# Re-planned order of the feed-forward layers: groups of 2, 3, 3 tiles, 4.3 items a batch, and the convolution's taps made between other jobs

### What is the reference?

```python
x = x + attn_a(layernorm(x))      # polynomial attention, 16 heads
x = x + ffn(layernorm(x))         # shared expert + 6 of 16 experts a token
x = x + attn_b(layernorm(x))      # causal convolution along the tokens, then silu
x = x + ffn(layernorm(x))         # the same weights again
```

### What was edited?

The planner: POOL's pace is set to 4.3 items a batch, for scatters and gathers. The groups are 2, 3, 3 tiles in layer 1 and, as before, 3, 3, 2 in layer 2. All tiles of layer 2 get L items first (`GATE_FIRST`: 10 tiles, 40 L items), and the S items of tiles 8 to 11 then lie in `soon`, which is taken only in layer 1, or when no R item is thought ready, or when a coming statistics job needs the slot of a tile whose S items are not done (`hindered`). Norms of layer 1 wait also for those S items (`holder`, and a wait in `norm` on ScalarE). The taps become five parts of a VectorE job (`taps`) and two PE/ACT steps (`taps`, `taps2`), planned when group 0's table is out; they use PSUM bank 3, which `ranks` shares, and tile 4's choice waits for them in the plan. Their scratch moves from `acc[:, 2]` to `rows[:, 16:18]`, so SyncE's load of tile 2's rows needs no wait for them; the load of tile 1's rows goes ahead of the wait on `made`.

```diff
--- before.py
+++ after.py
@@ -766,7 +766,8 @@
     group = {q: g for g, tiles in enumerate(groups) for q in tiles}
     alias = {group[q] for q in range(4, NT)}
     COST = {"stat": (0.4, 0.45, 0.3), "choose": (0.4, 0.55), "table": (0.05,), "shift": (0.3,),
-            "rows": (0.45, 0.45, 0.45, 0.2), "lag": (0.55, 0.45, 0.45, 0.6, 0.4), "conv": (0.55,), "more": (0.55,)}
+            "rows": (0.45, 0.45, 0.45, 0.2), "lag": (0.55, 0.45, 0.45, 0.6, 0.4), "conv": (0.55,), "more": (0.55,),
+            "taps": (0.5, 0.4, 0.35, 0.45, 0.45), "taps2": (0.0,)}
     FIRST, SPLITS = -10, NX + 2
     items, start, at_dve, at_act, at_pe, pool, order = [], {}, {}, {}, {}, [], []
     jobs = [(FIRST + 1.0 + q, 0, q, ("stat", 0, q)) for q in range(3)]
@@ -790,21 +791,32 @@
     def allowed(job):
         kind = job[0]
         if kind == "stat":
+            if job[1] == 1 and not all(p in shared_at and landed.get(group[p], 1e9) <= t for p in holder(job[2])):
+                return False
             return sum(k[0] == "norm" and pos[k] < n for k in pos) > len(order) - 4
+        if kind == "choose" and job[1] == groups[1][-1]:
+            return ("taps2",) in pos and pos[("taps2",)] + 3 <= n
         if kind == "places":
             return job[1] == 0 or ("weights", job[1] - 1) in pos
         return True
 
     def free(q):
 
-        held = [p for p in (*range(4), *range(NT, q + NT)) if p % 5 == (q + NT) % 5][-1:]
-        return all(landed.get(group[p], 1e9) <= t for p in held)
+        return all(landed.get(group[p], 1e9) <= t and shared_at.get(p, 1e9) < n - 1 for p in holder(q))
+
+    def holder(q):
+
+        return [p for p in (*range(4), *range(NT, q + NT)) if p % 5 == (q + NT) % 5][-1:]
+
+    def hindered():
+
+        return any(j[3][:2] == ("stat", 1) and j[0] <= t + 2 and any(p not in shared_at for p in holder(j[3][2])) for j in jobs)
 
     def urgency(entry):
 
         _, rank, number, job = entry
         if job[:2] == ("stat", 0) and job[2] > len(start):
-            rank = 1.5
+            rank = 1.2
         return rank, number
 
     def finished(job):
@@ -833,6 +845,13 @@
             at_pe.setdefault(n + 1, []).append(("experts", g))
             add(t + 2, 1, "table", g)
             add(t, 1, "shift", g)
+        elif kind == "table" and key[0] == 0:
+            add(t, 1.2, "taps")
+        elif kind in ("taps", "taps2"):
+            at_pe.setdefault(n + 1, []).append((kind, 0))
+            at_act.setdefault(n + 1, []).append((kind,))
+            if kind == "taps":
+                add(t + 3, 0.5, "taps2")
         elif kind == "shift":
             at_act.setdefault(n + 1, []).append(("exp", key[0]))
             add(t + 3, 1, "weights", key[0])
@@ -875,7 +894,7 @@
                 item = ("L", q, 0) if q in gate_first else ("S", q, 0, 0)
                 if q in gate_first and q not in put_off:
                     soon.append(("S", q, 0, 0))
-            elif soon:
+            elif soon and (q <= NT or not (left and landed.get(left[0][1], 1e9) + 3 <= t) or hindered()):
                 item = soon.pop(0)
             elif left and landed.get(left[0][1], 1e9) + 3 <= t:
                 item = left.pop(0)
@@ -960,7 +979,7 @@
             if units and units[0][0] <= pool_t:
                 _, what, q, b = units.pop(0)
                 pool.append((what, q, b))
-                pool_t += 3.5
+                pool_t += 4.3
                 if (q, b) == (groups[group[q]][-1], B - 1):
                     landed[group[q]] = pool_t + 2
                 continue
@@ -996,13 +1015,13 @@
 
 
         TT = 2 * NT
-        GROUPS = [range(0, 3), range(3, 6), range(6, 8), range(8, 11), range(11, 14), range(14, 16)]
+        GROUPS = [range(0, 2), range(2, 5), range(5, 8), range(8, 11), range(11, 14), range(14, 16)]
         GROUP = {q: g for g, tiles in enumerate(GROUPS) for q in tiles}
         NBK = [(TOPK * B * P * len(tiles) + NX * (P - 1)) // P for tiles in GROUPS]
         WE = 2 * IH
 
         PUT_OFF = range(TT - 4, TT)
-        GATE_FIRST = (*GROUPS[0], *PUT_OFF)
+        GATE_FIRST = (*GROUPS[0], *range(NT, TT))
         items, START, at_dve, at_act, at_pe, POOL, ROOT, POS, SUMS_AT, FIRST, END = ffn_schedule(GROUPS, NBK, GATE_FIRST, PUT_OFF)
         NI = len(items)
         is_r = lambda n: items[n][0] == "R"
@@ -1073,7 +1092,7 @@
         kcol = sb("kcol", [P, LAGS, KE])
         lag = sb("lag", [P, 3, E])
         pick = lag[:].rearrange("p i e -> p (i e)")[:, 0:B * TOPK * NX].rearrange("p (b k e) -> p b k e", b=B, k=TOPK)
-        scratch = acc[:, 2].rearrange("p b e -> p (b e)")
+        scratch = rows[:, 16:18].rearrange("p b e -> p (b e)")
         taps_raw = scratch[:, 0:4 * KE * 16]
         tw = taps_raw.rearrange("p (s h n) -> p s h n", s=4, h=KE)
         tri = scratch[:, 256:256 + P]
...
@@ -1232,12 +1252,10 @@
                 sp.dma_start(ws[:, k * (WE + NX) + WE:(k + 1) * (WE + NX)], gate[:, k * NX:(k + 1) * NX]).then_inc(s_ws, 16)
             for i in range(2):
                 gate_up_rows(i)
+            load_rows(1)
             sp.wait_ge(s["made"], 7)
-            load_rows(1)
             for i in range(2):
                 down_rows(i)
-            sp.wait_ge(s["taps_d"], 1)
-            sp.wait_ge(s["taps_a"], 3)
             load_rows(2)
             early = 2
             SUMS = by_time(SUMS_AT)
@@ -1397,6 +1415,7 @@
 
                         for p in [p for p in (*range(4), *range(NT, q + NT)) if p % 5 == (q + NT) % 5][-1:]:
                             act.wait_ge(s_sc[GROUP[p]], SCATTERED[GROUP[p]])
+                            act.wait_ge(s["t"], XIX(S_LAST[p]) + 1)
                 for b in (2 * part, 2 * part + 1):
                     last = act.activation(to[:, b], of[:, b], ACT.Identity, scale=rstd[:, k % 4, b:b + 1], bias=bias[:, k % 4, b:b + 1])
                     last.then_inc(s["norm"], 1)
@@ -1404,6 +1423,10 @@
                     act.wait_ge(s["norm"], B * k + B)
                     act.activation(warm[:, 1:2], warm[:, 1:2], ACT.Copy).then_inc(s["xn"], 1)
 
+            def taps_out(r):
+                act.wait_ge(s["taps_p"], r + 1)
+                act.activation(taps[:, 2 * r:2 * r + 2], TAPS.rearrange("p (m e) -> p m e", e=E), ACT.Copy).then_inc(s["taps_a"], 1)
+
             def split(i):
                 act.wait_ge(s_stage[i % 4], LANDED[i])
                 to = w2_of(EXPERTS[i])
@@ -1413,12 +1436,9 @@
             act.wait_ge(s["taps_in"], 16)
             act.activation(tw[:, 0:2], tw[:, 0:2], ACT.Sigmoid).then_inc(s["taps_a"], 1)
             act.wait_ge(s["made"], 11)
+            act.activation(warm[:, 0:1], warm[:, 0:1], ACT.Silu)
             act.activation(before[:], tri, ACT.Copy).then_inc(s["taps_a"], 1)
             act.activation(ones[:], tri, ACT.Identity, scale=0.0, bias=1.0).then_inc(s["taps_a"], 1)
-            for r in range(2):
-                act.wait_ge(s["taps_p"], r + 1)
-                act.activation(taps[:, 2 * r:2 * r + 2], psum[:, r, :].rearrange("p (m e) -> p m e", e=E), ACT.Copy).then_inc(s["taps_a"], 1)
-            act.activation(warm[:, 0:1], warm[:, 0:1], ACT.Silu)
             done = 0
             for n in range(FIRST, END):
                 if 0 <= n < NI and full(n):
@@ -1435,6 +1455,8 @@
...
+                    elif what in ("taps", "taps2"):
+                        taps_out(what == "taps2")
@@ -1454,23 +1476,28 @@
                 link(ins)
                 dve.memset(pad[:], 0.0)
 
-            def tap_columns():
+            def tap_columns(part):
+
                 sd, sa, be, ga = (tw[:, i] for i in range(4))
-                dve.wait_ge(s["taps_a"], 1)
-                link(dve.tensor_tensor(sa, sd, sa, ALU.mult))
...
-                last.then_inc(s["taps_d"], 1)
+                if part == 0:
+                    dve.wait_ge(s["taps_a"], 1)
...
+                elif part < 3:
+                    for m in (2 * part - 2, 2 * part - 1):
+                        link(dve.reduce_sum(kcol[:, m], be, AX.X))
+                        if m < LAGS - 1:
+                            link(dve.tensor_tensor(be, be, sa, ALU.mult))
+                else:
+                    for m in (2 * part - 6, 2 * part - 5):
+                        for k in range(KE):
+                            last = dve.tensor_scalar(zd[:, m, k], ident[:], kcol[:, m, k:k + 1], None, ALU.mult)
+                    if part == 4:
+                        last.then_inc(s["taps_d"], 1)
...
...
-            tap_columns()
             done = 0
             for n in range(FIRST, END):
                 if 0 <= n - 2 < NI and full(n - 2):
...
-                    else:
+                    elif what == "taps":
+                        tap_columns(*key)
+                    elif what == "conv":
                         add_convolution(*key)
 
         @block.tensor
         def _(pe):
-            def taps_to_all():
-                pe.wait_ge(s["taps_d"], 1)
-                pe.wait_ge(s["taps_a"], 3)
-                for r in range(2):
```

(61 more changed lines are left out.)

### What does the profiler show before the change?

One profiled execution on the slowest core, in us unless ns is written; L12 is line 12 of the kernel. 1 busy time (PEld: TensorE's weight loads), 2 busy tenths in 40 slices (PEclk: granted clock), 3 DMA queues, 4 the chain that ended last, 5 costly groups with the idle time before them and its releaser, 6 DMA issues.

```text
span 2264.4 us, 43979 instructions
## 1 busy us (share of the span) xinstructions
PE 1991.5 (88%) x11798; PEld 1393.7 (62%) x11798; DVE 1420.7 (63%) x3810; ACT 1221.7 (54%) x3024; POOL 1453.3 (64%) x2052
## 2 busy tenths in 40 slices
PE   5878999999768999999999997899994597899896
PEld 4434544444336777777777776676773476676674
DVE  3758787777866874444787442687762263647656
ACT  2565666575746555555556554455652354454452
POOL 1435545354853888885870188898468588828647
PEclk8798989798977999999999999899997799899998
DMA  4296779644425546665654365566642465656533
GB/s 115 44 230 135 193 201 227 143 104 83 85 83 162 171 145 212 203 203 166 184 179 143 97 201 180 166 195 194 191 151 111 151 213 179 201 163 206 178 96 100
DMA packets 262467, 361.45 MB, mean 160 GB/s; under 512 B 51553, under 2 KB 226977, under 8 KB 261537
## 3 DMA queue, kind: packets, MB, share of 16 engines
q1 hardware_dynamic: 224608, 256.35, 40.6%
q0 software_dynamic: 36864, 100.71, 13.7%
q10 hardware_dynamic: 768, 1.57, 0.5%
HBM read 209.34 MB, written 180.22 MB: 172 GB/s over the span
## 4 chain that ended last, share of the span: by engine, by line
POOL 33%; PE 26%; issue 5%; DVE 3%; DMA 2%; ACT 1%; SPq 0%; POOLq 0%; ACTq 0%; DVEq 0%
POOL rows L1329 14%; PE ffn_psum L1751 14%; POOL spaced L1304 10%; POOL xs L1314 8%; PE ffn_psum L1780 7%; PE ffn_psum L1760 2%; PE ffn_psum L1719 2%; DMA xin<-xs 1%; DMA rows<-ys,idx 0%; POOL f_rstd L1292 0%; DMA ys<-yo 0%; PE ffn_psum L1732 0%; PE ffn_psum L1796 0%; PE ffn_psum L1794 0%; DVE al L1524 0%
## 5 line engine op out<-in xcount | busy, mean ns | idle before, releaser
L1751 PE MATMUL ffn_psum<-w,xt 128*128 (+1 forms) x2152 | 742.0, 468 | 10.9 <-issue 10.4
L1780 PE MATMUL ffn_psum<-wd,ah 128*128 (+1 forms) x1806 | 452.2, 319 | 64.0 <-DVE al L1524 63.4
L1329 POOL DMA_INDIRECT rows<-ys,idx x384 | 378.8, 986 | 168.8 <-DMA ys<-yo 108.6
L1751 PEld LDWEIGHTS ffn_psum<-w,xt 128*128 128x128 f32 x2152 | 371.0, 192 | 140.3 <-issue 28.0
L1355 ACT ACTIVATE sg<-ffn_psum 128x176 f32<-128x176 f32 x602 | 190.8, 317 | 463.8 <-PE ffn_psum L1751 462.9
L1524 DVE TENSOR_TENSOR al<-ffn_psum,ah 128x256 fp32r<-128x256 f32 x602 | 254.3, 422 | 238.5 <-ACT ah L1362 229.8
L470 DVE TENSOR_TENSOR a<-a 128x1024 f32<-128x1024 f32 (+2 forms) x304 | 329.7, 1110 | 91.2 <-ACT a L366 90.6
L1314 POOL DMA_INDIRECT xs<-xn,idx x288 | 288.2, 1001 | 128.2 <-DVE idx L1572 81.1
L1780 PEld LDWEIGHTS ffn_psum<-wd,ah 128*128 128x128 f32 x1806 | 305.4, 193 | 89.4 <-issue 57.2
L366 ACT ACTIVATE a<-attn_psum 128x1024 f32<-128x1024 f32 (+1 forms) x320 | 290.3, 942 | 123.3 <-PE attn_psum L690 122.5
L1304 POOL TENSOR_TENSOR spaced<-f_ident 128x128 f32<-128x128 f32 x768 | 333.8, 435 | 18.2
(11 more groups left out here) (193 smaller groups left out, 2652.0 us busy)
## 6 DMA issues: line engine op xcount, KB each, us to landing
xin<-xs SPq DMA_DIRECT2D x474, 128.0 KB
ys<-yo SPq DMA_DIRECT2D x474, 128.0 KB
acc<-x SPq DMA_DIRECT2D x24, 512.0 KB, 4.4
qt<-by_head SPq DMA_DIRECT2D x42, 256.0 KB, 8.9
kt<-by_head SPq DMA_DIRECT2D x42, 256.0 KB, 8.2
xs<-x SPq DMA_DIRECT2D x3, 2944.0 KB, 20.3
by_head<-sq SPq DMA_DIRECT2D x14, 512.0 KB, 6.1
by_head<-cs SPq DMA_DIRECT2D x14, 512.0 KB, 7.9
```

The source lines that it names most:

```text
L1329: pool.indirect_dma_start(rowset(q, b)[:, k, :], None, ys[g % 3][0:NBK[g] * P, :], bass.IndirectOffsetOnAxis(at, 0)).then_inc(s_rows[j % 4 ...
L1751: last = pe.matmul(GU(n)[:, 0:wide], x[:, k * P:(k + 1) * P], of(k), start=k == 0, stop=k == KE - 1)
L1780: last = pe.matmul(Y(m), a[:, part * P:part * P + P], of(i), start=opens and j == 0, stop=closes(n) and j == len(terms) - 1, skip_group_ch ...
```

### What were the times without the change?

| | |
|---|---|
| median of 3 runs | 2268.78 us (2267.69 to 2274.3) |
| the profiled execution, whole | 2266.18 us |
| its span, first to last instruction | 2264.4 us |
| TensorE's mean granted clock | 0.930 of 2.4 GHz |
| instructions | 43979 |
| chain that ended last | POOL 33%, PE 26%, issue 5%, DVE 3%, DMA 2% of the span |

### Faster or slower?

The edit saved 3.7% of the run time.

The changed kernel takes **2187.56 us** in the median of 4 runs (2185.92 to 2189.49), the kernel before 2271.54 (2267.69 to 2278.79): a ratio of **0.963**, interval 0.960 to 0.966, so 84 us or 3.7% faster. The profiled execution took 2188.05 us, its span is 2186.2. The forecast was 2190 (2150 to 2245).

A forecast was written before the change was run, and what follows sets the result against it. PE sets the pace at 2.21 us an item but stands in three gaps, the order being planned for a faster POOL. Terms -31 - 57 + 10 - 8 + 11 - 5 - 3 + 4 = -79 from 2266.2: 2187 profiled, 2190 median (2150 to 2245).

The forecast's parts named there:

- the walk: Feed-forward timed by measured rates, 2.21 us an item and 9.6 us a scatter batch, from R0 at 850 to R4.
- R4's cover of 19 us: Before R4, tile 11's shared items were to keep PE busy to 1708, beyond the scatter's end at 1689.
- a wait for `xin<-xs`: Sign in PE's waits: no piece over 20 us for scattered rows; 40 us or more would prove the prediction wrong.
- POOL's waits for `ys`: Sign in POOL's waits: these would grow from 108.6 to about 150 us, harmless.
- Waits of VectorE on gathers: -31: VectorE's list: at pace 4.3 sums come later, so gaps of 16.6 and 14.0 us go: -31.
- Groups: that costs PE nothing itself: Layer 1 regrouping: blocks change places, 474 in all as before, no PE cost; tile 2's delay is in the walk.
- The wait for group 4: -57: Before R4: planned pace and kept shared items of tiles 8 to 11 remove PE's 56.6 us wait: -57.
- the term of -8: PE's clock: three fewer rises from the lower level after gaps, -8 us, between 0 and -15.
- predicted -3: Feed-forward start: taps out of the way bring the first norm earlier, -3 us, between 0 and -6.
- I had them cost +4: Between 703 and 853: the moved taps' work on VectorE and PE comes back, +4 us, between 2 and 6.
- One gap stays: Rival, before R4: tile 13's logits 70 us late, R4 waits about 50 us, 2240 us; chance 0.15.
- the slower case: Rival, before R3: POOL gathers tile 5 before scattering tile 8, scatter starts 1471, total 2305 us; chance 0.11.

The follow-up runs named there:

- b_pace43: Kernel before with only POOL's planned pace set from 3.5 to 4.3 items a batch: 2247.5 us, ratio 0.991.
- a_pace35: Changed kernel with POOL's planned pace back at 3.5 items a batch: 2254.6 us, ratio 0.995 to the kernel before.
- a_tapsahead: Changed kernel with the taps made ahead of everything again, same order of items: 2191.5 us, ratio 0.965 to the kernel before.
- b_taps: Kernel before with only the taps moved between other jobs: 2267.6 us, ratio 0.9994.
- b_groups: Kernel before with only the groups 2, 3, 3 in layer 1: 2299.5 us, ratio 1.014.

### Why was the prediction right?

**The total and the walk.** The time lay 2 us from the forecast, and the walk by rates was close nearly everywhere:

| | predicted | measured |
|---|---|---|
| R0 starts (first table load) | 850 | 842.2 |
| gather of tile 2 | 1211 | 1203.4 |
| scatter of tile 8 | 1335 | 1332.0 |
| its group's scatter ends | 1450 | 1459 |
| fill ends, R3 starts | 1471 | 1485 |
| scatter of tile 11 | 1574 | 1595.9 |
| its group's scatter ends | 1689 | 1721 |
| PE begins to stand before R4 | 1708 | 1696 |
| last table load | 2085 | 2085.6 |

That it came so near is in part luck: some of its parts were off and came out even. The scatters of three tiles took 126 us, not 115: I took 9.6 us a batch from 72 transfers beside R items alone. Here three roots of POOL lie between them, 5.6 us, and 72 transfers and spacing operations are busy 107 us where those were 101:

```profile
L1332 POOL DMA_INDIRECT xs<-xn,idx x72 | 74.4, 1033 | 16.4 <-issue 11.7 <-DVE idx L1599 4.7
L1322 POOL TENSOR_TENSOR spaced<-f_ident 128x128 f32<-128x128 f32 x72 | 33.0, 458 | 2.0
```

And R4's cover of 19 us was not there: the planner had used tile 11's shared items ahead of R3. PE stood 28.9 us; the sum had 10 for all such waits. Against these 19 stand R0's start, 8 us earlier than the walk had it (2.8 of them by the attention), and R4 and R5, which by ScalarE's silus took 210 and 148 us where the rates give 213 and 157. R3 took 218 us without its wait, where the walk had 219. The walk also has no term that tells a plan of 4.3 from one of 4.1 or 4.5, and these took 26 and 17 us more.

Of its signs two failed: a wait for `xin<-xs` of 28.9 us, where none over 20 was to be left, and POOL's waits for `ys`, which fell from 108.6 to 94.0 us and did not grow to 150.

**The split was wrong.** The step that failed is the sum as a sum. "Waits of VectorE on gathers: -31" stood as a term of its own; alone, the pace took those waits away (63.4 to 7.8 us) and gave 21 us, because the wait before R4 grew from 57 to 106. "Groups: that costs PE nothing itself" is wrong: alone they cost 31 us, and undone in the changed kernel 50. "The wait for group 4: -57", put down to the pace and the fill, is 21 us for the pace alone, none of it ahead of R4, and 0 for the fill alone; undone, the fill costs 74. What the runs show in its place: R4 starts when the scatter of tiles 11 to 13 has landed, and that scatter starts when tile 13's logits are out. In each of these kernels POOL was ready first and stood for `idx`, the row numbers made from these logits: 9.4 us in the kernel before, 34.6 with the pace alone, 29.8 with the groups undone, 23.8 with the fill undone, and in the changed kernel

```profile
1595.91 1.02 POOL L1332 DMA_INDIRECT xs<-xn,idx  x1 [7.11 <-DVE idx L1599]
```

The chain that ended last runs there over PE from 1204 us to that scatter. POOL's own row, from the gather of tile 2 on, is close behind: it had 7.1 us to spare, and tile 13's norm, which hangs on the gather of tile 5, ended at 1569.3, 5 us ahead of the first of its short items. So an edit ahead of R4 only moves PE's wait unless it brings tile 13's logits forward. The edits do that together: short items bring the logits early, the fill keeps PE busy meanwhile, the pace keeps the 25 us wait out of R1, and the groups put the short items of tile 13 at item 400 and not 419. The end of that scatter is 1113 us behind the attention's end in the kernel before (1774.9 - 661.8), 1119 with the pace alone, 1094 with the pace undone, 1104 with the groups undone, 1135 with the fill undone, and 1063 in the changed kernel. The rest is behind R4: from that scatter's end to the end of the kernel it is 489 us before, 464 in b_pace43, 499 in a_pace35 and 465 in the change. So of the gain some 50 us are ahead of R4, by the three edits together, and 25 behind it, by the pace alone; with the attention's 2.8 us that is the 78 of the two spans.

**The clock.** The mean granted clock rose from 0.930 to 0.945; the term of -8 wasn't tested by itself. With one gap of 28.9 us left the stretch of R3 is at 0.93.

**Start and taps.** The changed kernel's first part (ScalarE's first split, first norm; PE's first transposes):

```profile
673.60 0.42 ACT L1433 ACTIVATE wd<-ysh_sb 128x256 fp32r<-128x256 f32 x1 [4.10 <-DMA ysh_sb<-w]
...
674.92 2.06 ACT L1420 ACTIVATE xn<-acc,f_bias,f_rstd 128x256 f32<-128x256 f32 x4
...
677.36 0.66 PE L1749 MATMUL ffn_psum<-f_ident,xn 128*128 128x128 f32 x2 [18.40 <-ACT warm L1424]
```

The attention ended at 659.0 in this execution and at 661.8 in that of before, 2.8 us that are none of the change's. Against that the first norm is at 15.9 us and was at 19.7: -3.8, predicted -3. The splits wait for their weights, which land at 673.6, as the step said. The taps' matmuls now are

```profile
L1731 PE MATMUL ffn_psum<-rows,ones x16: 275/275/275, 764.2 to 770.1; 128*128 128x128 f32 x16
```

in two sets of 1.06 us at 764.2 and 769.4. I had them cost +4 with VectorE's part. From the first shared item to R0 it is 148.4 us by ScalarE's first silus, 151.4 before, with the taps inside; so nothing was given back that shows there. R0 starts 8.5 us earlier against the attention's end, predicted 3.5. By the runs the taps are worth 0 or 4 us. In the traces of the changed kernel and of a_tapsahead, both taken from the attention's end, R0 starts 3.3 us earlier with the taps moved (183.2 and 186.5) and the kernel ends 0.9 us earlier (1527.2 and 1528.1): what is gained at the start has all but gone at the end, in one trace of each.

**The rule on the shared port.** The prediction weighed the Trainium skill's "SBUF — State Buffer" (its reading of the port diagram, under "SBUF: two separate sides") on the eight diagonal operations and came to no change; b_taps and a_tapsahead are within their intervals of it and don't test the rule. In the changed kernel's trace the eight are

```profile
L1498 DVE TENSOR_SCALAR rows<-f_ident,kcol x8: 275/322/641, 760.3 to 763.1; 128x128 f32<-128x128 f32 x8
```

and took up to 641 ns where they took 282 to 286 alone; the spacing operations that start among them took 410 and 417 ns, near their median of 412. So if one engine held the other there, it was VectorE that was held, and the 1.7 us for the scatters don't show.

**Rivals.** "One gap stays" did come true in part, at 28.9 us; the slower case didn't, since POOL took the scatters of tiles 8 to 10 ahead of tile 5's gather, 3 us from where the walk had them. In b_groups, where tile 8's scatter started at 1410.3, short of that case's 1435 and still ahead of tile 5's gather, the cost was 31 us.

### What carries over to other kernels?

Where two engines take turns as the bound, a gain on one is worth nothing until its counterpart's next job starts earlier: walk the times of both engines from hand-over to hand-over, and don't add up the waits that an edit removes. Test a plan as a whole and then take its parts out one at a time; three edits that bring -21, +31 and -1 us alone are, with the taps, 84 us faster together. A planner's cost constant is to be set from the trace (9.6 us a batch over 2.21 us an item), and then tried on both sides, since its order moves in whole steps: 4.1 and 4.5 cost 26 and 17 us.

### What did the runs show of the hardware that I had not expected?

A shorter small operation between POOL's indirect transfers makes this kernel slower. With it at 0.412 us, and 1.59 us from one transfer to the next, the blocks that SyncE loads come at 44 in 100 us; at 0.248 us and 1.43 us they come at 16 in 100 us, DMA's busy share falls from 0.59 to 0.36, and the kernel takes 464 us more; a step of 0.03 us costs 48. The indirect transfers take no longer themselves, and PE, when idle, waits mostly for nothing that the profile names.

The packets of the two traces say where the time is: a packet of 1024 bytes in the queue of SyncE's transfers takes 46 ns in the median in both, one of 4096 bytes in POOL's queue 159 ns in both. But from 943 to 1040 us in the slow kernel SyncE's queue starts no packet in 15 stretches of over 1 us, 67 us in sum; from 860 to 960 us in the changed kernel in 2, 4 us in sum. So its transfers are not moved more slowly, they start late. What holds them, was not found.

The attention, which no kernel here changes, ended between 656.4 and 668.4 us in the profiled executions. A difference of a few us between two single traces says nothing until it is taken from such a common point.
